# Two small loads that nothing reads, at the head of ScalarE's DMA queue

### What is the reference?

```python
x = x + L0_xattn(layernorm(x), ctx)     # both directions: x attends to ctx, ctx to x, then a gate
x = x + L0_ffn(layernorm(x))            # 8 experts of 128, top 2, plus a shared one of 256
x = x + L1_xattn(ctx, ctx, layernorm(x), wi, mask)   # q = ln(x) @ wi, k = v = ctx @ wi
x = x + L1_ffn(layernorm(x))            # 8 experts of 176, top 2, plus a gated shared one of 352
```

### What does the change do?

A tile `touched` of 32 partitions and 128 bytes on each is added. ScalarE issues two loads into it before its other two: 32 rows of 64 bytes from the transposed context, and as many from the context. No engine reads the tile. SyncE waits for both at the very end, before it waits for the stores.

```diff
+        touched = sb("touched", [32, 2, 16])
...
+        touch_in = sem("touch_in")
...
                 sp.dma_start(d["out"][:, s, :], x_out[:, s, :]).then_inc(stored, 16)
+            sp.wait_ge(touch_in, 16 * 2)
             sp.wait_ge(stored, 16 * PAIRS)
...
         @block.scalar
         def _(act):
+            act.dma_start(touched[:, 0, :], d["ctxT"][0][0:32, 0:16]).then_inc(touch_in, 16)
+            act.dma_start(touched[:, 1, :], rows_dram[0:32, 0:16]).then_inc(touch_in, 16)
             act.dma_start(x_in[:, :, :], d["x"]).then_inc(x_loaded, 16)
             act.dma_start(second_w[:, 0:n_second], d["second_w"]).then_inc(second_in, 16)
```

### What did one profiled run look like?

One profiled execution on the slowest core, in us unless ns is written; L12 is line 12 of the kernel. 1 busy time (PEld: TensorE's weight loads), 2 busy tenths in 40 slices (PEclk: granted clock), 3 DMA queues, 4 the chain that ended last, 5 costly groups with the idle time before them and its releaser, 6 DMA issues. The chain is left out here.

```text
span 94.7 us, 1973 instructions; the slowest of 8 cores (92.0 to 94.7 us)
## 1 busy us (share of the span) xinstructions
PE 84.1 (89%) x667; PEld 69.3 (73%) x667; DVE 55.1 (58%) x207; ACT 40.1 (42%) x108; POOL 15.8 (17%) x40
## 2 busy tenths in 40 slices
PE   5987969998599794999999996999979799999990
PEld 5985416556379693899999823498959699989990
DVE  0145156898018646694797585763955889567311
ACT  3222203739712043554771709787004395555100
POOL 7131200000000202000594020000021000037700
PEclk9999999999999999669999999999999999999999
DMA  2989999999999999999400000000000000000001
GB/s 27 330 228 253 258 334 329 289 361 337 329 363 335 264 296 294 303 278 274 178 10 0 0 0 0 0 0 7 3 0 0 0 0 7 0 0 0 10 0 55
DMA packets 5354, 13.62 MB, mean 144 GB/s; under 512 B 512, under 2 KB 2816, under 8 KB 5088
## 3 DMA queue, kind: packets, MB, share of 16 engines
q1 hardware_dynamic: 5056, 12.57, 43.6%
q10 hardware_dynamic: 288, 0.92, 3.2%
HBM read 13.36 MB, written 0.13 MB: 142 GB/s over the span
## 5 line engine op out<-in xcount | busy, mean ns | idle before, releaser
L528 PE MATMUL ps<-xnT,up 128*128 128x112 f32 (+2 forms) x132 | 23.1, 327 | 0.0
L528 PEld LDWEIGHTS ps<-xnT,up 128*128 128x128 f32 (+1 forms) x132 | 20.9, 200 | 0.3
L550 PE MATMUL ps<-down,hu 128*128 128x128 f32 (+1 forms) x96 | 13.5, 280 | 0.0
L517 PE MATMUL ps<-rows,pT 125*64 125x128 f32 (+1 forms) x192 | 11.8, 275 | 1.6 <-issue 1.2
L499 PE MATMUL ps<-cols,qk 128*64 128x500 f32 x48 | 11.3, 594 | 1.4 <-DMA cols<-in_ctxT 0.9
L517 PEld LDWEIGHTS ps<-rows,pT 125*64 125x64 f32 (+1 forms) x192 | 10.4, 137 | 2.6 <-issue 2.4
L550 PEld LDWEIGHTS ps<-down,hu 128*128 128x128 f32 (+1 forms) x96 | 12.0, 191 | 0.2
L475 POOL TENSOR_TENSOR hu<-hu,gate_rows 128x224 f32<-128x224 f32 (+1 forms) x16 | 8.5, 555 | 21.8 <-ACT gate_rows L708 21.7
L460 POOL TENSOR_TENSOR rstd<-var,minus_half 128x1 f32<-128x1 f32 x8 | 4.4, 550 | 46.4 <-DVE var L811 46.4
L1042 DVE SCALAR_TENSOR_TENSOR hu<-sg,ps 128x112 f32<-128x112 f32 (+2 forms) x33 | 9.7, 318 | 1.7 <-ACT sg L764 1.4
L764 ACT ACTIVATE sg<-ps 128x224 f32<-128x224 f32 (+2 forms) x25 | 7.7, 319 | 6.5 <-PE ps L528 5.3
(11 more groups left out here) (139 smaller groups left out, 106.6 us busy)
## 6 DMA issues: line engine op xcount, KB each, us to landing
rows<-in_ctx SPq DMA_DIRECT2D x12, 256.0 KB, 12.1
cols<-in_ctxT SPq DMA_DIRECT2D x6, 500.0 KB, 11.6
up<-in_up SPq DMA_DIRECT2D x1, 1760.0 KB, 22.8
up<-in_up SPq DMA_DIRECT2D x1, 1280.0 KB, 15.3
down<-in_down SPq DMA_DIRECT2D x1, 896.0 KB, 23.8
second_w<-in_second_w ACTq DMA_DIRECT2D x1, 770.0 KB, 7.8
down<-in_down SPq DMA_DIRECT2D x1, 640.0 KB, 16.8
spread<-in_spread SPq DMA_DIRECT2D x1, 336.0 KB, 22.7
```

Source lines behind the costliest of these rows:

```text
L517: mm = pe.matmul(bank[HALF * half:HALF * half + HALF, :], pT[real_rows(s), s, j, HALF * half:HALF * half + HALF], rows[real_rows(s), s, ha ...
L528: mm = pe.matmul(ring(name)[0:M, part * n:part * n + n], up[layer][:, part, t * 128:t * 128 + M], xs, start=True, stop=True)
L550: mm = pe.matmul(ps[:, SUM_BANKS[s], 0:D], hu[0:M, t, s, :], down[layer][0:M, t, :], start=first, stop=last)
```

### How long did it take before?

| | before |
|---|---|
| time, median of 3 runs | 96.34 us (95.73 to 96.97) |
| the profiled execution: time; span of its slowest core | 96.5 us; 94.7 us |
| spans of the 8 cores | 92.0, 93.2, 92.5, 94.7, 92.4, 92.7, 92.2, 94.5 us |
| mean granted clock | 0.982 on cores 3 and 7, 1.000 on the others |
| busy: TensorE / VectorE / ScalarE / GpSimd | 84.1 / 55.1 / 40.1 / 15.8 us |
| loaded | 13.36 MB |

### What was expected?

The prediction took the kernel to wait for data in the first 14 us, where the change acts. Delay passed on, 0.1 us, plus transfer, 0.2 us, made 0.3 us; it forecast 96.6 us, between 95.4 and 97.7.

### What happened to the run time?

Run time went up by 6.9%.

The changed kernel takes 103.16 us (median of 4 runs, 101.88 to 104.51) against 96.13 us for the kernel before: a ratio of 1.069, with an interval of 1.061 to 1.077. It is slower by 7 us. (Some executions of any kernel on eight cores take some per cent longer, with a lower granted clock on some cores; every ratio here leaves them out, so a ratio and two medians need not fit exactly.)

The account below looks back on a forecast made before the run.

Parts of the forecast that it names:

- Issue delay: Head of ScalarE's queue: two small loads ahead put x and second_w about 0.9 us later.
- Issue delay taken for landing delay: Layer norm of x, begun at 4.18 us when x landed, and everything behind it move by up to 0.9 us.
- The remark that the change leaves SyncE's issues alone: First scores: the transposed context's chunks come through SyncE's queue, whose issues the change does not touch.
- Delay swallowed by the waits for the context: First scores: waits of 0.81 and 0.88 us for context chunks swallow most of 0.9 us; about 0.1 us passes.
- Transfer time of the small packets: DMA engines, full up to 50 us: 64 packets, four per engine, at most 0.5 us; 0.2 us in the sum.
- The clock as the way to slower: Idle TensorE lowers the granted clock again, 0.79 over 8 us: 1.7 us; 98.9 us with nothing swallowed; slower 0.06.
- The hope for a faster first touch: Early context loads, about 250 GB/s against 330 later, speed up; with the clock dip gone might pass 2%; faster 0.04.

### Why was the prediction wrong?

The main cause: the two small loads delay the issue of x on ScalarE's queue by 0.91 us (0.73 to 1.64), and that puts it behind SyncE's first 500 KB load of the transposed context, issued at 1.17 us, and level with the second, issued at 1.64 us. On the slowest core x is then first read at 11.35 us and not at 4.18. With no small load at all and x merely issued at 1.74 us, the kernel took 1.075 times the time before; the changed one took 1.069 times.

- **Issue delay: right.** Two issues ahead of x were put at 0.9 us; they took 0.91.
- **Issue delay taken for landing delay: wrong, the step that failed.** The prediction moved everything behind x by up to 0.9 us, as much as the issue. x landed 7.2 us later. The time from issue to landing was taken as fixed (3.3 us); it was 3.1 to 3.6 us on all cores with x issued first, and 6.5 to 9.6 us behind the context load. With both small loads ahead of x but the context loads held back to 2.35 us, x took 3.4 to 4.2 us and the kernel 1.014 times the time before. The remark that the change leaves SyncE's issues alone was true, and was the danger: they stayed where they were and x fell behind them.
- **Delay swallowed by the waits for the context: right in kind, far too small in size.** The prediction counted two waits, 0.81 and 0.88 us. The first was that of a weight load alone, while TensorE itself went on multiplying. From the first transpose to the end of the first scores the kernel before took 7.97 us; a core at full clock that found its context loaded took 6.39 us. So the waits could swallow 1.6 us of a delay, and not 7.2. What a delay of 0.9 us with x still ahead of the context costs, no run shows.
- **Transfer time of the small packets: too small to see.** It was put at 0.2 us. With the two small loads behind x and the second block of weights the ratio was 1.000 (0.995 to 1.004). Their number was off (96 packets, not 64), without effect.
- **The clock as the way to slower: it happened, for longer and on all cores.** The prediction gave 0.06 for slower and named one more dip like the one before, a mean of 0.79 over 8 us, worth 1.7 us. On the slowest core the granted clock was at 0.50, which is 1.2 GHz, for 13.6 us, after TensorE had stood idle from 6.36 us on. From the first transpose to the end of the first scores took 10.18 us (13.30 to 23.48), where a core at full clock, with x late as well (first read at 9.65 us), took 6.39: 3.8 us on this core. Twenty more multiplications of ones during the wait left only one of eight cores at half clock there, and the whole kernel got back about 2.2 us. The Trainium skill, "TensorE: Matmul & The Clock Gate", section "What's actually happening", says that the array's clock is gated to half or full by how busy the engine has been; the windows of 1 us agree, 0.50 from 9 to 22 us, behind the idle stretch, and 1.00 from 23 us on, when the scores had been running since 19.23 us.
- **The hope for a faster first touch: not seen.** The prediction left open that touching the two tensors early speeds up the first context loads. With the small loads at the head, the DMA engines of the slowest core moved 2.5 MB up to 12 us, against 2.6 MB before. Behind x, where they disturb nothing, the small loads gave no gain either (1.000), but there they come after the first context load and are no first touch.

The sum on the slowest core, up to the end of the first scores (14.10 before, 23.48 us after): 7.17 us (x) + 3.79 us (half clock) - 1.58 us (waits that are gone) = 9.38 us. Later the kernel gets 1.4 us back, most of it at the sums with the context rows: before, TensorE stood 1.22 us in front of them at 26.25 us, and afterwards it did not. The trace names no releaser for that wait, but it fits the load of the context rows for this pair, which was issued at 12.82 us and landed 13.3 us later, at 26.1. What is left is 8.0 us, 94.7 to 102.7, in the longest of the four executions; by the ratio of 1.069 the loss is nearer 7 us.

How the DMA engines share is left open in part. The Trainium skill, "DMA: Bandwidth & Descriptors", section "Queues, rings and completion order", says that each DMA engine takes turns between the queues it has work for, packet by packet. From 2 to 3 us of the kernel before this fits (94 packets of SyncE's queue, 91 of ScalarE's). With x issued at 1.49 us and the context at 1.17 it does not show: until 5 us no packet of ScalarE's queue ran on the slowest core, while some 0.5 MB of SyncE's did. In the changed kernel SyncE's queue had moved 0.7 MB by 6 us, as much as its first weights and the first context load together (194 and 500 KB), and ScalarE's next to nothing. It looks as if a load's packets become ready in the order of issue over both queues; no run isolates that, and the spread with x issued level with the context load (first read at 5.8 to 8.0 us) speaks against a strict order.

### What carries over to other kernels?

A small load that the first computation needs is best issued ahead of the first large load of any queue, not only ahead in its own: here 0.91 us of issue became 7.2 us of landing. Before putting anything ahead of such a load, look in the timeline for what the other queues issue in the next microsecond, and price the change by what it falls behind, not by the issues it adds. Idle time of TensorE that grows can cost twice: here the granted clock halved behind 6.94 us of it, and the steps after it took 3.8 us longer than at full clock.

### What did the runs show of the hardware that was not expected?

- The time from issue to landing of the same 128 KB load went from 3.1 us to 9.6 us with its issue moved by 0.9 us, and rose with it: 3.1 to 3.6 us on the eight cores when issued at 0.74 us, 4.5 to 6.7 at 1.17, 5.5 to 6.2 at 1.49, 6.5 to 9.6 at 1.64, 6.8 to 8.6 at 1.74. With the context loads held back to 2.35 us it was 3.4 to 4.2 when issued at 1.65.
- The context gained what x lost: on the slowest core its first load landed at 9.4 us with x issued first, and at 7.2 us in the changed kernel, both issued at about 1.17 us.
- For about a microsecond the DMA engines moved little with much outstanding: on the slowest core of the changed kernel, from 4 to 5 us, 24 packets and 42 GB/s, between stretches of 173 and 251 GB/s. Why is open.
- A load of 32 rows of 64 bytes makes 48 packets (336 packets on ScalarE's queue with one such load, 384 with two, 288 with none), and the two of them behind the 900 KB of x and the second block of weights changed the time by less than 0.5%.
